# Attention block and mixture of experts on one core: routed results scattered to their tokens' rows, an output projection of five terms, and repeated channels made by the store

## What was changed

Each table entry now has two numbers: the token, and the row of `y_rows` where its result belongs (token, or 8192 + token for the second choice; unused entries point to spare rows behind). In the second stage SP loads these destinations, and POOL scatters each tile's results to them, each scatter after the one before it has landed. In the third stage one plain DMA loads both results of 128 tokens. The arithmetic that moved places to the results' order is gone, and the table is shorter. The output projection splits its 192 input channels as 128 + 64 instead of 96 + 96, with the last 64 channels held twice (high in one half of the partitions), so five matmuls take the place of six. The repeated channels of the attention rows are written by a second ACT copy; those of the stored rows by a second DMA, where POOL made a copy.

```diff
-TABLE = E * REGION + ROUTED_TILES * P
+TABLE = E * REGION + E * P
-ZERO_RUN, ZERO_PARTS = 24, 3
+ZERO_RUN, ZERO_PARTS = 40, 5
+FILL = TABLE // (P * ZERO_RUN)
...
@@ SP, first stage
-                    reach(sp, xn2_twice, s.n(-3 + 1))
-                    sp.dma_start(batch_rows(xn2_rows, s, -3), xn2[:, :, :]).then_inc(xn2_out, 16)
+                    reach(sp, xn2_ok, s.n(-3 + 1))
+                    rows = batch_rows(xn2_rows, s, -3)
+                    sp.dma_start(rows[:, :, 0:C], xn2[:, :, :]).then_inc(xn2_out, 16)
+                    sp.dma_start(rows[:, :, C:CX], xn2[:, :, P:C]).then_inc(xn2_out, 16)
@@ SP, second and third stage
+            def load_tile_dest(t, slot):
+                sp.dma_start(tile_dest[:, slot:slot + 1], table[bass.ds(first_row(t), P), 1:2], allow_slow_non_contiguous=True).then_inc(tile_dest_in[slot], 16)
...
-                if tiles(s, -3) and routed(-3):
-                    slot = s.slot(-3, 4)
-                    reach(sp, b_yo, s.n(-3 + 1))
-                    sp.dma_start(y_rows[bass.ds(s.linear(U * P, (s.u - 3) * P), P), :], yo[:, slot, :]).then_inc(y_out[slot], 16)
+                    if s.number() == RT + 2:
+                        for y in y_put:
+                            sp.wait_ge(y, 16 * RT // 4)
+                    sp.dma_start(yg[:, slot, :, :], routed_rows(s, -2)).then_inc(yg_in[slot], 16)
+                if tiles(s, -2) and routed(-2):
+                    slot = s.slot(-2, 4)
+                    reach(sp, y_put[slot], s.dma(-2 - 4, 4))
+                    load_tile_dest(s.n(-2), slot)
@@ POOL
-                if batches(s, -3):
-                    repeat_last(xn2, xn2_ok, xn2_twice, s, -3)
...
-                if tiles(s, -2) and not routed(-2):
...
-                    pool.tensor_copy(tile_places[:, slot, :], src).then_inc(b_places, 1)
...
-                    for c in range(2):
-                        pool.indirect_dma_start(yg[:, slot, c, :], None, y_rows,
-                                                bass.IndirectOffsetOnAxis(ap=tile_places[:, slot, c:c + 1], axis=0)).then_inc(yg_in[slot], 16)
+                if tiles(s, -4) and routed(-4):
+                    slot = s.slot(-4, 4)
+
+                    reach_alone(pool, pool_passed, (tile_dest_in[slot], s.dma(-4, 4)), (b_yo, s.n(-4 + 1)),
+                                (y_put[s.slot(-4 - 1, 4)], s.dma(-4 - 1, 4)))
+                    pool.indirect_dma_start(y_rows, bass.IndirectOffsetOnAxis(ap=tile_dest[:, slot:slot + 1], axis=0),
+                                            yo[:, slot, :], None).then_inc(y_put[slot], 16)
@@ DVE
-                for h in range(2):
-                    ins = dve.tensor_tensor(ol[0:HALF, h, :].rearrange(by_piece, j=J, i=PIECES), o_ps[:, h],
-                                            oh[0:HALF, h, :].bitcast(F32).rearrange(by_piece, j=J, i=PIECES), ALU.subtract)
+                for h, rows in ((0, P), (1, CB)):
+                    ins = dve.tensor_tensor(ol[0:rows, h, :].rearrange(by_piece, j=J, i=PIECES), o_ps[0:rows, h],
+                                            oh[0:rows, h, :].bitcast(F32).rearrange(by_piece, j=J, i=PIECES), ALU.subtract)
@@ ACT
-                    act.activation(o_rows, orow_ps.rearrange("p (j c) -> p j c", j=J), ACT.Copy).then_inc(orow_copied, 1)
+                    attended = orow_ps.rearrange("p (j c) -> p j c", j=J)
+                    act.activation(o_rows[:, :, 0:C], attended, ACT.Copy)
+                    act.activation(o_rows[:, :, C:CX], attended[:, :, P:C], ACT.Copy).then_inc(orow_copied, 1)
@@ PE
-                        (oh[0:HALF + 1, 0, t], wo_h[:, 0, :]), (oh[0:HALF + 1, 0, t], wo_l[:, 0, :]), (ol[0:HALF, 0, t], wo_h[0:HALF, 0, :]),
-                        (oh[0:HALF, 1, t], wo_h[0:HALF, 1, :]), (oh[0:HALF, 1, t], wo_l[0:HALF, 1, :]),
-                        (ol[0:HALF, 1, t], wo_h[0:HALF, 1, :])])
+                        (oh[:, 0, t], wo_h[:, :]), (oh[:, 0, t], wo_l[:, :]), (ol[:, 0, t], wo_h[:, :]),
+                        (oh[:, 1, t], wo_b[:, :]), (ol[0:HALF + 1, 1, t], wo_c[:, :])])
...
-                        ins = pe.transpose(bank[0][0:HALF, at:at + P], o_rows[:, j, h * HALF:(h + 1) * HALF], ident[:, :])
+                        ins = pe.transpose(bank[0][:, at:at + P], o_rows[:, j, h * P:(h + 1) * P], ident[:, :])
```

More of the change, by code:

```diff
@@ L41 @@
 EPS_IN, EPS_LN, EPS_ATTN = 1e-6, 1e-5, 1e-6
-POOL_CONSTANTS, DVE_CONSTANTS = 15, 5
+POOL_CONSTANTS, DVE_CONSTANTS = 13, 8
 VX_POOL = 6
@@ L127, in metaformer @@
         res_rows = nc.dram_tensor("res_rows", [TOKENS, C], F32, kind="Internal").ap()
-        y_rows = nc.dram_tensor("y_rows", [ROUTED_TILES * P, C], F32, kind="Internal").ap()
+        y_rows = nc.dram_tensor("y_rows", [2 * TOKENS + FILL, C], F32, kind="Internal").ap()
         wa_h = sb("wa_h", [P, NEXP, 2 * F], F32R)
@@ L139, in metaformer @@
         qb = sb("qb", [P, 3 * C], F32R)
-        wo_h = sb("wo_h", [HALF + 1, 2, C], F32R)
-        wo_l = sb("wo_l", [HALF + 1, 2, C], F32R)
+        wo_h = sb("wo_h", [P, C], F32R)
+        wo_l = sb("wo_l", [P, C], F32R)
+        wo_b = sb("wo_b", [P, C], F32R)
+        wo_c = sb("wo_c", [HALF + 1, C], F32R)
         unused = sb("unused", [P, 2 * J])
@@ L179, in metaformer @@
         rstd2 = sb("rstd2", [P, J])
-        xn2 = sb("xn2", [P, J, CX])
+        xn2 = sb("xn2", [P, J, C])
         logit = sb("logit", [P, J, E])
@@ L192, in metaformer @@
         place = sb("place", [P, 2, J * 2], U32)
-        ids = sb("ids", [P, 2, J, ENTRY], I32)
-        places = sb("places", [P, BATCH, J * 2])
+        ids = sb("ids", [P, 2, J, 2, ENTRY], I32)
+        place_f = sb("place_f", [P, 2, J * 2])
+        fill = sb("fill", [P, FILL * ENTRY], I32)
         second = sb("second", [P, BATCH, J])
@@ L200, in metaformer @@
         need = sb("need", [P, E])
-        move = sb("move", [P, E])
         ends = sb("ends", [1, 3, E])
@@ L206, in metaformer @@
         flat = vx[:, :, :, :].rearrange("p j i c -> p (j i c)")
-        zero_run = TABLE * ENTRY // (P * ZERO_RUN)
-        zero_u = xn2[:, :, :].rearrange("p j c -> p (j c)")[:, 0:zero_run].bitcast(U32)
+        zero_run = FILL * ENTRY
+        fill_i = fill[:, :]
+        zero_u = fill[:, :].bitcast(U32)
         head_i = flat[0:HALF, TABLE // P:TABLE // P + HALF].bitcast(I32)
@@ L214, in metaformer @@
         tile_e = flat[0:1, (E + 4) * RT:(E + 5) * RT]
-        o_rows = xn[:, :, 0:C]
+        o_rows = xn
         x2t = xt
@@ L235, in metaformer @@
         at += 2 * RT
-        moved, queue_place, mix = (flat[:, at + n * 2 * TILES:at + (n + 1) * 2 * TILES] for n in range(3))
-        mix = mix.rearrange("p (k t) -> p k t", k=2)
-        at += 6 * TILES
+        mix = flat[:, at:at + 2 * TILES].rearrange("p (k t) -> p k t", k=2)
+        at += 2 * TILES
         mix_e = flat[:, at:at + TILES]
@@ L245, in metaformer @@
         tile_ids = sb("tile_ids", [P, 4], U32)
-        tile_places = sb("tile_places", [P, 4, 2], U32)
+        tile_dest = sb("tile_dest", [P, 4], U32)
         bank = [ctx.enter_context(nc.psum_tensor(f"bank{i}", [P, 512], F32)) for i in range(8)]
@@ L254, in metaformer @@
         orow_ps = bank[6][:, 0:J * C]
-        o_ps = bank[0][0:HALF, :].rearrange("p (h i j w) -> p h j i w", h=2, i=PIECES, j=J)
+        o_ps = bank[0][:, :].rearrange("p (h i j w) -> p h j i w", h=2, i=PIECES, j=J)
         proj_ps = bank[7][:, 0:J * C]
@@ L270, in metaformer @@
         zero_made = sem("zero_made")
+        ids_made = sem("ids_made")
         table_zero = sem("table_zero")
@@ L282, in metaformer @@
         proj_ok, res_ok = map(sem, ("proj_ok", "res_ok"))
-        bn2_ok, mv2_ok, std2_ok, rstd2_ok, xn2_ok, xn2_twice = map(
-            sem, ("bn2_ok", "mv2_ok", "std2_ok", "rstd2_ok", "xn2_ok", "xn2_twice"))
+        bn2_ok, mv2_ok, std2_ok, rstd2_ok, xn2_ok = map(
+            sem, ("bn2_ok", "mv2_ok", "std2_ok", "rstd2_ok", "xn2_ok"))
         res_out, xn2_out = sem("res_out"), sem("xn2_out")
@@ L296, in metaformer @@
         act_passed, pool_passed, dve_passed, pe_passed = map(sem, ("act_passed", "pool_passed", "dve_passed", "pe_passed"))
-        total_in_ok, iota_ok, total_ok, plan, plan_ok, move_ok, moved_ok, exp_ok, weights_ok = map(
-            sem, ("total_in_ok", "iota_ok", "total_ok", "plan", "plan_ok", "move_ok", "moved_ok", "exp_ok", "weights_ok"))
+        total_in_ok, iota_ok, total_ok, plan, plan_ok, exp_ok, weights_ok = map(
+            sem, ("total_in_ok", "iota_ok", "total_ok", "plan", "plan_ok", "exp_ok", "weights_ok"))
         tile_ids_in, xg_in, xs_in = sems("tile_ids_in", 4), sems("xg_in", 4), sems("xs_in", 4)
+        tile_dest_in, y_put = sems("tile_dest_in", 4), sems("y_put", 4)
         b_xt_ps, b_xh, b_xl, b_g, b_u, b_gate, b_hid, b_ht, b_hh, b_hl, b_y, b_yo = map(
@@ L304, in metaformer @@
         y_out, yg_in, resg_in = sems("y_out", 4), sems("yg_in", 4), sems("resg_in", 4)
-        b_places, b_part, b_both, b_done = map(sem, ("b_places", "b_part", "b_both", "b_done"))
```

(90 more changed lines are left out.)

## The computation

```python
# x: (32, 16, 16, 192), i.e. 8192 tokens of 192 channels; 12 heads of 16; 8 routed experts and 1 shared, 384 wide
x = x + attention(ln_c(x))            # layernorm, q k v, relu + eps, linear attention, 16 pieces mixed by w_piece
    # out = einsum(q, kv);  return out @ w_out + b_out
t = to_tokens(x)
t = t + ffn(ln_t(t))
def ffn(x):                           # per token: shared expert + its 2 best of 8 experts
    shared_out = (silu(x @ Wg_s) * (x @ Wu_s)) @ Wd_s
    logits = x @ W_router + expert_bias
    top_vals, top_idx = top_k(logits, 2)
    rw = softmax(top_vals)
    out_e = (silu(x @ Wg_r[e]) * (x @ Wu_r[e])) @ Wd_r[e]
    return shared_out + sum(rw * out_e for e in top_idx)
```

## The kernel as it stood

| what | value |
|---|---|
| time, median of 3 runs | 1178.1 us (1176.82 to 1181.51) |
| profiled execution | 1180.64 us, span 1178.9 us, granted clock 0.966 |
| busy | PE 1063.1 us (90%), DVE 840.7 (71%), POOL 617.3 (52%), ACT 569.5 (48%) |
| 240 to 420 us (batches) | PE 169.3, DVE 152.3, POOL 149.5, ACT 133.5 of 180 us |
| 500 to 900 us (routed tiles) | PE 380.3, DVE 236.4, POOL 109.7, ACT 147.4 of 400 us |
| 980 to 1150 us (shared tiles) | PE 170.0, DVE 152.0, POOL 111.5, ACT 67.1 of 170 us |
| 1150 to 1179 us (end) | PE 18.5 of 29 us, granted clock 0.81 |
| six down matmuls near 1167 us | 0.87 us |

### Its profile

The page is one execution under the profiler, slowest core; times in us unless marked ns, Lnnn a source line. Parts: engine busy times, 40 slices in busy tenths (PEclk is TensorE's granted clock), DMA queues, the critical chain, the costliest instruction groups (busy, mean ns, idle before and its releaser), DMA issues.

```text
span 1178.9 us, 30917 instructions
## 1 busy us (share of the span) xinstructions
PE 1063.1 (90%) x8745; PEld 925.3 (78%) x8746; DVE 840.7 (71%) x2271; ACT 569.5 (48%) x1346; POOL 617.3 (52%) x989
## 2 busy tenths in 40 slices
PE   3979999999999996199999999999999999999996
PEld 2566666666666664199899999999999999999996
DVE  3568898888888887365555555555555568889986
ACT  3657677767777673133333333333333334433431
POOL 3346888888888886522222222222222216666665
PEclk9979999999999997599999999999999999999998
DMA  2612122222222222112222222222222235555553
GB/s 53 223 62 77 62 82 62 86 75 73 71 74 84 62 75 88 28 59 70 67 66 67 70 66 67 70 66 67 68 65 66 69 97 156 162 163 167 161 164 109
DMA packets 111314, 103.71 MB, mean 88 GB/s; under 512 B 34881, under 2 KB 100482, under 8 KB 111234
## 3 DMA queue, kind: packets, MB, share of 16 engines
q1 hardware_dynamic: 94466, 71.22, 19.9%
q0 software_dynamic: 16768, 31.48, 9.4%
HBM read 61.94 MB, written 40.70 MB: 87 GB/s over the span
## 4 chain that ended last, share of the span: by engine, by line
PE 47%; issue 7%; POOL 4%; DMA 1%; DVE 0%; POOLq 0%; ACT 0%; DVEq 0%
PE bank L1064 26%; PE bank L1233 12%; PE bank L1244 5%; POOL vx L609 3%; PE bank L1211 3%; POOL tile_places L606 1%; DMA vx<-xn_rows,tile_ids 0%; DMA vx<-y_rows,tile_places 0%; POOL table L550 0%; POOLq L606 0%; DVE ol L903 0%; POOLq L92 0%; DVE vx L928 0%; POOLq L106 0%; ACT oh L1042 0%
## 5 line engine op out<-in xcount | busy, mean ns | idle before, releaser
L593 POOL DMA_INDIRECT vx<-xn_rows,tile_ids x133 | 125.7, 945 | 325.6 <-DMA tile_ids<-table 184.3
L1042 ACT ACTIVATE oh<-bank 128x384 fp32r<-128x384 f32 x200 | 98.2, 491 | 322.4 <-PE bank L1244 322.4
L967 ACT ACTIVATE vx<-vs,piece 128x384 f32<-128x384 f32 x320 | 174.8, 605 | 76.5 <-PE bank L1107 76.5
L923 DVE TENSOR_TENSOR vx<-vx,bank 128x384 f32<-128x384 f32 x200 | 110.7, 554 | 131.2 <-ACT vx L1051 111.9
L1233 PE MATMUL bank<-wd,oh 128*128 (+1 forms) x600 | 176.3, 348 | 5.0 <-DVE ol L903 5.0
L1064 PE MATMUL bank<-wa_h,xh 128*128 (+1 forms) x400 | 154.3, 386 | 21.9 <-issue 21.9
L609 POOL DMA_INDIRECT vx<-y_rows,tile_places x128 | 123.2, 963 | 67.5 <-POOL tile_places L606 46.0
L550 POOL DMA_INDIRECT table<-ids,place x128 | 127.2, 994 | 56.3 <-issue 31.1
L1051 ACT ACTIVATE vx<-bank 128x384 f32<-128x384 f32 x200 | 98.4, 492 | 98.5 <-PE bank L1064 91.2
L903 DVE TENSOR_TENSOR ol<-bank,oh 128x384 fp32r<-128x384 f32 x200 | 111.4, 557 | 40.9 <-ACT oh L1042 39.0
L935 DVE TENSOR_REDUCE vx<-bank 128x192 f32<-128x384 f32 x200 | 111.3, 557 | 39.5 <-PE bank L1233 39.4
(11 more groups left out here) (184 smaller groups left out, 2341.5 us busy)
## 6 DMA issues: line engine op xcount, KB each, us to landing
y_rows<-vx SPq DMA_DIRECT2D x136, 96.0 KB
xn_rows<-xn SPq DMA_DIRECT2D x32, 256.0 KB, 2.0
vx<-xn_rows SPq DMA_DIRECT2D x64, 128.0 KB, 2.5
xin<-in_x_dram SPq DMA_DIRECT2D x32, 192.0 KB, 2.5
res_rows<-res SPq DMA_DIRECT2D x32, 192.0 KB
xin<-res_rows SPq DMA_DIRECT2D x64, 96.0 KB
out_dram<-vx SPq DMA_DIRECT2D x64, 96.0 KB
table<-xn SPq DMA_DIRECT2D x3, 1728.0 KB, 6.9
```

The source lines that it names most:

```text
L593: pool.indirect_dma_start(xg[:, slot, :], None, xn2_rows, bass.IndirectOffsetOnAxis(ap=tile_ids[:, slot:slot + 1], axis=0)).then_inc(xg_in ...
L967: ins = act.activation(vx[:, :, i, :], vs[:, :, :], ACT.Copy, scale=piece[:, i:i + 1])
```

## Forecast, written ahead of the run

PE, ACT and POOL share the batch loop; PE paces the routed stage and was full in the shared stage until 1150 us. +2 + 0 - 5 + 1 was given as -2 to -4 us: 1174.5 us, range 1164 to 1198.

## Measured

Change in run time: -0.9%.

The changed kernel takes 1166.9 us, median of 5 runs (1166.57 to 1169.01), against 1177.91 us for the kernel before in the same session: ratio 0.991, 95% interval 0.9896 to 0.9925. The profiled execution took 1169.01 us, span 1167.2 us. The time lies in the forecast range of 1164 to 1198 us, 7.6 us under the forecast 1174.5.

A forecast was written before the change was run, and what follows sets the result against it.

The forecast's parts named there:

- less work for the table's zeroing and the places changes little: Clearing of the table and moving of places: less of this work was to change the time little; no size given.
- Batch stage: Loop per batch: 0.22 us less PE work, an added ACT copy of about 0.35 us, POOL's 0.32 us copy gone; +2 us.
- Routed stage: Routed tiles: PE sets the pace at 3.41 us; the scatter chain turns in about 3 us; no change.
- Seam: Between routed and shared tiles: waiting for the last scatter costs perhaps 1 us, mostly staying in the buffers.
- End: Shared stage's end: one plain load per tile replaces POOL's gathers, whose late data stopped and slowed PE; about -5 us.
- The way to the slower side: Routed stage: scatters queued behind gathers land in 3.6 us, not 2.8; 136 tiles take 0.3 us longer; kernel 1215 us.

## Review

### Why the prediction was right, and where it was wrong

**The main cause was not in the sum.** The forecast was a gain of 2 to 4 us (its terms add up to 2, the time given means 3.6); the kernel gained 11.0 us (1177.91 to 1166.9). That the time still fell in the forecast's range of 1164 to 1198 us is luck in good part: the width of the range held a cause that nobody had counted, and a gain of over 0.5% had been given a chance of 0.37. The main cause is a wait that the change took away in passing: before, the zeros that clear the table were read from the tile into which the second layernorm writes, so its first write was held for 6.9 us on DVE, PE stood 6.1 us, and then ran at a granted clock of 0.50 from 65 to 75 us. The kernel before with those zeros in a tile of their own, and the same 5.2 MB still cleared, took 1168.98 us against 1179.38 (ratio 0.9926). The step of the prediction that failed is "less work for the table's zeroing and the places changes little": it weighed the volume of the transfers and not who waits for them. The removed wait is two lines of the whole diff, and the wait itself stands in the trace of the kernel before. With this wait put back into the changed kernel, DVE was held 4.8 us and the kernel was 6.8 us slower (ratio to the kernel before 0.9968 against 0.991).

**Batch stage, forecast +2 us.** The terms were 0.22 us of PE a batch less, as the output projection went from six matmuls to five, and an ACT copy of 0.35 us more in front of a PE wait. The direction was right, the copy's size was not: it put ACT's next copy 0.15 us later. With the six-term projection put back, the changed kernel was 4.1 us faster (ratio 0.9875 against 0.991), and PE's waits for ACT from 150 to 420 us fell from 13.7 to 5.0 us. The place was not as forecast either: over 25 steady batches the new projection costs 0.8 us, since the longer ACT side and the shorter PE side cancel; in the traces 0.9 us is lost before the first batch, 1.0 up to the 7th and 2.5 after the 32nd. What is left of the change (POOL's copy gone, less of each table entry rewritten, no moving of places, a smaller table) gives 4.3 us: the kernel before with only the zeros moved to a tile of their own reaches the routed stage at 491.46 us, the changed one with the old projection at 487.20. No run takes these four apart, and each number is from one trace. I had valued them only in part. Apart from the wait, the stage is thus 0.9 us longer (492.38 against 491.46 us); that this is near the forecast +2 is luck, as two larger terms cancel, 5.2 us lost by the projection and 4.3 us gained.

**Routed stage, forecast no change.** Half right. The chain in which each scatter waits for the one before it did not bind: a scatter lands 2.4 us after its start, where 2.8 had been assumed, a tile takes 3.4 us, and no wait of PE for POOL is listed from 500 to 900 us. But 125 tiles take 430.18 us instead of 426.13. The loss sits in a pause of PE once in four tiles, in the median 0.70 us before and 0.84 us after. With plain stores in place of the scatters it was 0.71 us and the tiles took 426.28 us. A load more on SP, or a small second gather on POOL, did not lengthen it (426.07 and 426.14 us). So the scatter costs 4 us against a plain store, not through a wait that the profile names; by what means is open.

**Seam, forecast +1 us.** At the seam from the routed to the shared tiles the third stage waits for the last scatter. The traced execution of the changed kernel took 63.01 us there against 61.26 before, with PE waiting 1.1 us for a plain load. But in the two other traces with scatters (the wait put back, the six terms put back) it took 61.41 us, and the changed kernel's four other runs were 1.3 to 2.4 us shorter than the traced one. So the 1.75 us most likely belong to that execution, and the seam costs about 0.2 us.

**End, forecast -5 us.** Right in the mechanism: POOL's late gathers no longer hold up the last tiles. PE's longest wait from 1100 us on went from 2.7 to 1.2 us, and the granted clock stayed at 1.00 up to 1160 us, where the kernel before, 12 us longer, had 0.57 from 1160 to 1165 us. The last 55 tiles take 174.01 us instead of 179.75. In every trace of a kernel with the plain load of both results they take 174.0 us, in every one with POOL's gathers between 176.4 and 179.8, so the gain is 2.4 to 5.7 us from one trace to the next, and the forecast 5 lies in its upper half. Scatter and plain load together are about even: the end gives back what the routed stage lost.

**The way to the slower side** (scatters landing in 3.6 us, and the kernel at 1215 us) did not come about; the median landing was 2.4 us, the longest 3.8. By the forecast's own sum, 0.2 us from one landing to the next scatter, it would have cost 0.4 us a tile over the pace of 3.41, and not 0.3.

### What to carry to other kernels

A buffer borrowed as the source of a long transfer is a wait for its next writer. Here that one wait kept DVE from all later work for 6.9 us and so stopped the pipeline, and the 6.1 us for which PE stood were paid again in part by the slow clock behind them. Read a diff for the waits it removes as well as for the work, and look up each of them in the trace by name, even if it occurs only once. And where two engines share a loop evenly, as PE and ACT did here, moving a little work from one to the other may gain nothing in the steady part; look at the start and the drain.

### What the runs showed of the hardware

- A hold of DVE is paid more than once: 6.9 us of it put the 7th batch 11.9 us later (96.07 against 84.19 us), 4.8 us put it 7.5 us later (94.49 against 86.97). In the first case one batch interval grew from 11.2 to 17.9 us by the stall, and the next from 12.5 to 16.8 us, with the granted clock at 0.50 up to 75 us.
- PE's pause once in four tiles, in which it waits for no event that the profile shows, has a median of 0.70 us with plain stores of the results or with a second gather of 64-byte rows beside them (0.71), and of 0.84 us with POOL's scatters of the results to DRAM.
- Two ACT copies in a row overlap: one of 128x128 took 0.25 us, and the next copy started 0.15 us after it.
- Scattering 128 rows of 768 bytes took POOL 0.98 us and landed after 2.4 us; gathering 128 rows of 1 KB took 0.96 us in the same kernel and landed after 2.8 us.
